# Later transposes of x, two gelus queued earlier, and a last pair finished by VectorE

**Profiler page.** The page is one execution under the profiler, slowest core; times in us unless marked ns, Lnnn a source line. Parts: engine busy times, 40 slices in busy tenths (PEclk is TensorE's granted clock), DMA queues, the critical chain, the costliest instruction groups (busy, mean ns, idle before and its releaser), DMA issues.

```text
span 1303.3 us, 20308 instructions; the slowest of 8 cores (1295.4 to 1303.3 us)
## 1 busy us (share of the span) xinstructions
PE 1249.5 (96%) x6028; PEld 558.4 (43%) x6028; DVE 1055.5 (81%) x1459; ACT 817.2 (63%) x1298; POOL 276.7 (21%) x328
## 2 busy tenths in 40 slices
PE   3999999999999999999999999999999999999996
PEld 1444444444434344434444444444444444444442
DVE  6876787778777988988888898898988989889671
ACT  3778677874667757464664847657476574755640
POOL 3030022101212222312222131212312123121211
PEclk9999999999999999989999999999999999999999
DMA  9999399944696558657475565847568366583544
GB/s 288 327 304 309 117 292 316 295 130 151 200 243 136 115 114 142 123 100 131 93 134 107 93 122 102 154 91 123 118 109 157 82 123 118 112 142 63 90 69 60
DMA packets 258011, 198.50 MB, mean 152 GB/s; under 512 B 212336, under 2 KB 220528, under 8 KB 257648
## 3 DMA queue, kind: packets, MB, share of 16 engines
q0 software_dynamic: 36992, 118.51, 35.1%
q1 hardware_dynamic: 220912, 78.71, 30.7%
HBM read 105.96 MB, written 41.94 MB: 113 GB/s over the span
## 4 chain that ended last, share of the span: by engine, by line
PE 62%; DVE 18%; DVEq 5%; issue 5%; ACT 5%; DMA 4%; POOL 1%; SPq 0%; ACTq 0%; POOLq 0%
PE pp L1222 23%; PE pa L693 14%; PE pp L1230 11%; PE pp L1255 8%; PE pp L1237 4%; DVE u L891 3%; DVE ta L896 3%; ACT qx2o L1042 2%; DVE u L875 2%; DMA w2f<-wq 2%; DVE ks L515 1%; DVEq L517 1%; PE pp L1218 1%; PE pt L655 1%; DVE u L249 1%
## 5 line engine op out<-in xcount | busy, mean ns | idle before, releaser
L1222 PE MATMUL pp<-w1t,xf 128*128 128x512 fp8e4 x2048 | 456.0, 381 | 0.0
L693 PE MATMUL pa<-xrf,wqt 128*128 128x512 bf16 x1536 | 343.6, 384 | 5.6 <-DVE ks L515 2.9
L1222 PEld LDWEIGHTS pp<-w1t,xf 128*128 128x128 f16 x2048 | 195.8, 98 | 243.5 <-issue 18.6
L693 PEld LDWEIGHTS pa<-xrf,wqt 128*128 128x128 bf16 x1536 | 150.5, 99 | 186.1 <-issue 16.2
L1042 ACT ACTIVATE qx2o<-u,cst,st_s 128x1024 f16<-128x1024 f32 x128 | 151.3, 1228 | 75.2 <-DVEq L903 75.2
L1015 ACT ACTIVATE h<-pp,st_d 128x1024 bf16<-128x1024 f32 x128 | 140.9, 1101 | 80.8 <-PE pp L1222 79.1
L1255 PE MATMUL pp<-w2f,qx2f 128*128 128x512 fp8e4 x768 | 168.7, 382 | 7.1 <-DMA qx2f<-qx2o 4.7
L875 DVE SCALAR_TENSOR_TENSOR u<-h,ta,g 128x1024 f32<-128x1024 bf16 x128 | 160.9, 1309 | 10.0 <-ACT qx2o L1042 9.4
L1024 ACT ACTIVATE sqj<-h 128x1024 bf16<-128x1024 bf16 x128 | 135.3, 1057 | 18.9 <-ACT h L1015 0.4
L891 DVE SCALAR_TENSOR_TENSOR u<-u,ta,bl 128x4096 f32<-128x4096 f32 x32 | 143.5, 4484 | 2.8 <-issue 0.4
L896 DVE TENSOR_REDUCE ta<-u 128x1 f32<-128x4096 f32 x32 | 141.3, 4417 | 2.4 <-issue 0.4
(11 more groups left out here) (158 smaller groups left out, 1331.0 us busy)
## 6 DMA issues: line engine op xcount, KB each, us to landing
wst<-w POOLq DMA_DIRECT2D x44, 512.0 KB, 7.7
w2f<-w POOLq DMA_DIRECT2D x32, 512.0 KB, 13.2
out<-xb POOLq DMA_DIRECT2D x31, 512.0 KB, 4.1
xb<-x POOLq DMA_DIRECT2D x28, 512.0 KB, 4.9
xb<-x SPq DMA_DIRECT2D x27, 512.0 KB, 8.1
at_scr<-atb SPq DMA_DIRECT2D x16, 512.0 KB, 8.2
out<-of POOLq DMA_DIRECT2D x32, 256.0 KB, 5.8
out<-eab POOLq DMA_DIRECT2D x32, 256.0 KB, 5.7
```

Source lines behind the costliest of these rows:

```text
L693: mm = t.matmul(PS[3 * (s % 2) + q][:, :], WQT[:, 3 * j + q, c, :], XRF[:, i % 2, c, :], start=(c == 0), stop=(c == 7))
L1222: mm = t.matmul(o[2 * (q % 2) + h], XF1H[:, r, k, :], W1T[:, k, 1024 * q + 512 * h:1024 * q + 512 * (h + 1)], start=False, stop=(k == 7))
```

**Timings so far.**

| what | value |
|---|---|
| time, median of 3 runs | 1304.38 us |
| the profiled execution, its own time | 1305.49 us |
| its span on the slowest core | 1303.3 us |
| spans of the eight cores | 1295.4 to 1303.3 us |
| TensorE busy | 1249.5 us, 96% |
| VectorE busy | 1055.5 us, 81% |
| ScalarE busy | 817.2 us, 63% |
| GpSimd busy | 276.7 us, 21% |
| plain stores of 512 KB (31), issue to landing, median | 4.1 us |
| accumulating stores of 256 KB (64), the same | 5.7 and 5.8 us |
| VectorE, scaled addition of one 128x512 half | 0.75 us |

**Reference program.**

```python
x = L0_attn_x                              # (8, 4096, 1024)
xn = layernorm(x)
# attention part
q, kv, a = split(rmsnorm(xn) * gamma @ w_qkva.T)
a = sigmoid(a)
attn = q * scan(kv_t = a_t * kv_(t-1) + kv_t)    # along the sequence
# ffn part, act_quant: 8-bit rows; weight_quant: -1, 0, 1
h = act_quant(layernorm(xn)) @ weight_quant(w1).T + b1
h = gelu(h)                                # 4096 wide
h = act_quant(layernorm(h)) @ weight_quant(w2).T + b2
out = x + attn + h
```

**Patch.** The four transposes of a group move from slots 5 and 6 to slots 5, 6 and 7 (each one or two products later), and ScalarE's copies move with them. In the first cycle of the second part one gelu and its square go ahead of the quantisation of tile 1; in the second cycle one more goes ahead of a ScalarE step of the first layernorm. The last pair holds its x tiles, with the attention added, in their buffers; VectorE adds the second product there and SyncE stores the halves plainly. Its third quarter starts with the 20 contraction blocks whose weights need no restoring, and the other 12 follow after the fourth step.

```diff
-AHEAD = ((3, 4), (1, 2), (2, 2), ...
+AHEAD = ((3, 4), (1, 3), (2, 2), ...
...
 # ScalarE, attention part
-                    second_turn = s == 7 or (1 <= i < NG - 1 and j == 6)
-                    if second_turn:
+                    middle = 1 <= i < NG - 1
+                    if s == 7:
                         xr_out(m0 + 1)
+                    if middle and j == 6:
+                        xr_out(m0)
+                    if middle and j == 7:
+                        xr_out(m0 + 2)
+                        xr_out(m0 + 3)
                     if s >= 1:
                         atb(s - 1)
-                    if 1 <= i < NG - 1 and j == 5:
-                        xr_out(m0)
-                    if second_turn:
+                    if middle and j == 6:
+                        xr_out(m0 + 1)
+                    if s == 7:
                         xr_out(m0 + 2)
                         xr_out(m0 + 3)
...
 # TensorE, attention part: after product q of the slot, transposes of tile m
                     if 1 <= i < NG - 1 and j == 5:
-                        turn = {0: (m0,), 2: (m0 + 1,)}
+                        turn = {2: (m0,)}
                     if 1 <= i < NG - 1 and j == 6:
-                        turn = {0: (m0 + 2,), 1: (m0 + 3,)}
+                        turn = {0: (m0 + 1,), 2: (m0 + 2,)}
+                    if 1 <= i < NG - 1 and j == 7:
+                        turn = {0: (m0 + 3,)}
...
 # GpSimd: tiles 30 and 31 are added but not stored, and not accumulated
-                    g.wait_ge(s_add, n + 1)
-                    g.dma_start(rows(out_h, n), XS[s]).then_inc(s_xo[s], 16)
+                    if n < NTL - 2:
+                        g.wait_ge(s_add, n + 1)
+                        g.dma_start(rows(out_h, n), XS[s]).then_inc(s_xo[s], 16)
...
 # SyncE, LAST = ((30, 0), (31, 0), (30, 1), (31, 1))
+                for k, (n, half) in enumerate(LAST):
+                    sync.wait_ge(s_fin, k + 1)
+                    h = slice(512 * half, 512 * (half + 1))
+                    sync.dma_start(rows(out_h, n)[:, h], XS[x_slot(n)][:, h]).then_inc(s_last, 16)
+                sync.wait_ge(s_last, 16 * 4)
...
 # VectorE
+                def finish(n, half, bank, step):
+                    h = slice(512 * half, 512 * (half + 1))
+                    v.wait_ge(s_m2, m2(NP - 1, step))
+                    v.wait_ge(s_d2, n + 1)
+                    v.wait_ge(s_add, n + 1)
+                    v.scalar_tensor_tensor(XS[x_slot(n)][:, h], bank, ST_D2[:, n % 4:n % 4 + 1],
+                                           XS[x_slot(n)][:, h], A.mult, A.add).then_inc(s_fin, 1)
...
                     if P == NP - 1:
+                        qa, qb, qc, qe = banks(P)
+                        finish(30, 0, qa, 2)
+                        finish(31, 0, qb, 4)
+                        finish(30, 1, qc, 3)
+                        finish(31, 1, qe, 8)
                         break
...
 # ScalarE, second part, first cycle
                 first(3, 0)
-                round2(1, 0)
-                round2(1, 1)
                 first(3, 1)
-                round2(1, 2)
-                round2(1, 3)
+                for c in range(4):
+                    round2(1, c)
                 act_r1(sc, 4)
...
                     if P == NP - 1:
-                        out11(P)
-                        out21(P)
-                        direct12(P)
-                        direct22(P)
                         break
...
 # TensorE, second product
+                def part(P, out, r, half, ks, fresh, last):
+                    for k in ks:
+                        if k == ks[0] or k % 8 == 0:
+                            t.wait_ge(s_qt[k // 8], 16 * (2 * P + r + 1))
+                        mm = t.matmul(out, QX2F[:, r, k, :], W2T[:, k, 512 * half:512 * (half + 1)],
+                                      start=(fresh and k == ks[0]), stop=(last and k == ks[-1]))
+                    return mm
...
+                    if P == NP - 1:
+                        part(P, a, 0, 0, range(32), True, True).then_inc(s_m2, 1)
+                        part(P, c, 0, 1, range(KW, 32), True, False)
+                        part(P, b, 1, 0, range(32), True, True).then_inc(s_m2, 1)
+                        t.wait_ge(s_b12, KW // KT)
+                        part(P, c, 0, 1, range(KW), False, True).then_inc(s_m2, 1)
+                        part(P, e, 1, 1, range(32), True, True).then_inc(s_m2, 1)
                         return
```

More of the change, by code:

```diff
@@ L72 @@
 SUM_SLOT = (20, 46)
+LAST = ((30, 0), (31, 0), (30, 1), (31, 1))
 NP = NTL // 2
 KW = 12
+KT = 3
 ND = 5
-AHEAD = ((3, 4), (1, 2), (2, 2), (2, 2), (2, 2), (2, 2))
+AHEAD = ((3, 4), (1, 3), (2, 2), (2, 2), (2, 2), (2, 2))
 STEADY = (1, 1)
@@ L197, in build_program @@
         s_xo = [SEM(f"s_xo{r}") for r in range(4)]
+        s_fin = SEM("s_fin")
+        s_last = SEM("s_last")
         s_g2l = SEM("s_g2l")
@@ L783, in b_gpsimd @@
                 add_store(3)
-                for P in range(NP):
+                for P in range(NP - 1):
                     a, b = 2 * P + 2, 2 * P + 3
[L786 to L802, removed]
-                        accumulate(2 * P, 0, s_of11, OF[:, :], s_acc11)
-                        accumulate(2 * P, 1, s_of12, EA, s_acc12)
+                    rsd(a)
+                    if P == 0:
+                        accumulate(2 * P, 0, s_of11, OF[:, :], s_acc11)
+                    if a + 2 < NTL:
+                        add_store(a + 2)
+                    if a + 5 < NTL:
+                        next_x(a + 5)
+                    if P >= 1:
+                        accumulate(2 * P, 0, s_of11, OF[:, :], s_acc11)
+                    rsd(b)
+                    if b + 2 < NTL:
+                        add_store(b + 2)
+                    accumulate(2 * P, 1, s_of12, EA, s_acc12)
+                    if b + 5 < NTL:
+                        next_x(b + 5)
                     accumulate(2 * P + 1, 0, s_of21, OF[:, :], s_acc21)
                     accumulate(2 * P + 1, 1, s_of22, EB, s_acc22)
[L807 to L810, removed]
+                g.wait_ge(s_acc11, 16 * (NP - 1))
+                g.wait_ge(s_acc12, 16 * (NP - 1))
+                g.wait_ge(s_acc21, 16 * (NP - 1))
+                g.wait_ge(s_acc22, 16 * (NP - 1))
             def b_sync(sync):
@@ L912, in weight_sums @@
                 def weight_sums(out, x, y, done):
-                    for k in range(0, KW, 3):
-                        v.tensor_tensor(out[:, k:k + 3, :], x[:, k:k + 3, :], y[:, k:k + 3, :],
+                    for k in range(0, KW, KT):
+                        v.tensor_tensor(out[:, k:k + KT, :], x[:, k:k + KT, :], y[:, k:k + KT, :],
                                         A.subtract, saturate=False).then_inc(done, 1)
@@ L1245, in second @@
                         t.wait_ge(s_wsgn, 64)
[L1246 to L1257, removed]
+                    if P < ND:
+                        for step, out, r, half in ((2, a, 0, 0), (3, c, 0, 1), (4, b, 1, 0), (8, e, 1, 1)):
+                            part(P, out, r, half, range(32), True, True).then_inc(s_m2, 1)
+                        return
+                    if P == NP - 1:
[5 more added lines that the diff above has]
+                        part(P, e, 1, 1, range(32), True, True).then_inc(s_m2, 1)
                         return
@@ L1267, in second @@
                             if p == 0:
-                                t.wait_ge(s_t1, KW // 3)
+                                t.wait_ge(s_t1, KW // KT)
                             mm = product(e, S1, T1, True, True)
@@ L1273, in second @@
                             if p == 0:
-                                t.wait_ge(s_t2, KW // 3)
+                                t.wait_ge(s_t2, KW // KT)
                             mm = product(b, S2, T2, False, True)
@@ L1285, in second @@
                             if p == 0:
-                                t.wait_ge(s_t3, KW // 3)
+                                t.wait_ge(s_t3, KW // KT)
                             mm = product(b, S3, T3, False, True)
@@ L1296, in second @@
                             if p == 0:
-                                t.wait_ge(s_t4, KW // 3)
+                                t.wait_ge(s_t4, KW // KT)
                             product(b, A22, T4, False, False)
```

**Forecast.** The prediction took TensorE as the bound, busy 1249.5 of 1303.3 us. Gains of 7 + 8 + 4 + 2.5 = 21.5 us, less 1.5 for new waits, gave 1284 us, range 1277 to 1296.

**Effect.** New time over old: 0.986, so faster.

The changed kernel takes 1285.96 us (median of 5 runs, 1284.44 to 1305.59) against 1304.38 us: a ratio of 0.986, 95% interval 0.9844 to 0.9876, or 18.4 us (1.4%) less. The forecast was 1284 us. In some runs, the profiled execution of the changed kernel among them, the cores of one die are disturbed (there two cores took 1301.3 and 1303.9 us at a clock of 0.974, the other six 1277.1 to 1282.1 us at 0.994 to 0.999), so the ratios and the ranges of the experiments leave such runs out, and the rows of after are those of core 3, the core whose rows of before are shown above: 1303.3 us then, 1281.8 us now.

What follows compares the result with a forecast made beforehand.

Steps and rivals of the forecast that it cites:

- only TensorE's idle time and clock: Whole kernel: TensorE, busy 1249.5 of 1303.3 us, sets the time, so only its idle time and clock can give anything.
- The transposes: Attention part: 7.7 us of waiting for VectorE's normalised tile and 2.7 us of lower clock; 7 of about 11 us gained.
- back at the scan: Attention part, two products later: VectorE is 13.08 of 15 us busy, so some of the transposes' wait should return.
- The fear that ScalarE would copy the last tile out too late: Next group's first product: six waits of 2.5 us, each with 2.7 us of lower clock, 31 us; 1320 us, slower 0.03.
- The gelus: Second part: moving gelus ahead removes waits of 2.5 and 2.4 us and the clock loss behind each; 8 of about 10.
- The order of the last pair: Last pair: 20 of 32 products run earlier, 4.4 us, covering the 4.7 us wait for the second row's transposes; 4 taken.
- The end: After the last product: VectorE's 0.75 us and a plain store should take some 6 us instead of 8.7; 2.5 saved.
- The give-back: Whole kernel: 1.5 us subtracted from the summed gain of 21.5 us for new waits.
- the lower clock behind each gelu wait: Second part: a clock loss behind each of the two gelu waits, 3.2 us at 0.60 in one, removed with them.

**Why the prediction was right, and which of its terms were not.**

**The cause of the gain.** The change saves 18.4 us (1304.38 to 1285.96 us) because TensorE stands idle less, for transposed tiles in the attention part and for a transposing DMA in the last pair, and because the last store ends sooner. Each part was undone alone: with the last pair as before the kernel took 1296.41 us, so the last pair brings 10.4 us; with the transposes as before it took 1292.09 us, so they bring 6.1 us. What is left, about 2 us, is the share of the two gelu moves, and with both undone the kernel took 1288.02 us, 2.1 us more. The main cause is the last pair, 10.4 of 18.4 us: about half of that is the wait for the DMA and the lower clock behind it, and half the time from the last product to the end, 8.7 us before and 3.5 after.

**That only TensorE's idle time and clock can give anything was right.** On core 3, from the second product of pair 2 to that of pair 14, 662.3 us before and 662.2 us after, nothing moved. The gain lies where TensorE waited, in the attention part, the first cycles and the last pair, and in the stretch behind its last product, where not TensorE but the last store sets the time.

**The transposes: right in size, but for where the rest stayed.** The forecast took 7 of some 11 us (its terms, 7.7 us of waiting and 2.7 of lower clock, make 10.4), because VectorE, 13.08 of 15 us busy there, would give some of the wait back at the scan. Measured 6.1 us. The waits of the transposes on core 3 fell from 7.7 to 3.1 us. Nothing came back at the scan (2.9 us before, 3.0 after); what is left stands at the transposes themselves, 2.1 us of it in one wait with a clock of 0.89 behind it. The fear that ScalarE would copy the last tile out too late, which was to end at 1320 us, did not come true: TensorE waited 0.3 us for such a copy.

**The gelus: the step that failed.** The prediction said that moving each gelu ahead removes its wait and the clock loss behind it, and took 8 of about 10 us. Measured: about 2 us for both (0.9 to 2.1 by the times; about 3 us by the traces, in the stretch from the start of the second part to the second product of pair 2), and 0.5 us for the first move alone (1286.48 us without it) and 0.5 to 0.9 us for the second (1286.42 and 1286.84 us). On core 3 TensorE did get past the first gelu without waiting, 4.3 us earlier, and then stood 3.5 us, with 1.7 us of lower clock behind it (32 products took 8.77 us in place of 7.08), for the next gelu that ScalarE keeps behind a quantisation. That quantisation starts when VectorE's chain has its scale (rows of ScalarE on core 3, before and after; the time in brackets is ScalarE's own wait):

```profile
498.16 1.24 ACT L1042 ACTIVATE qx2o<-u,cst,st_s 128x1024 f16<-128x1024 f32 x1 [1.66 <-DVEq L903]
```

```profile
491.23 1.24 ACT L1069 ACTIVATE qx2o<-u,cst,st_s 128x1024 f16<-128x1024 f32 x1 [5.18 <-DVEq L917]
```

The second part began at 391.9 and 385.2 us, so VectorE got there 106.2 us after its beginning in the one and 106.0 us in the other, busy for 92.1 and 93.1 us of the 106: the gelu moves did not make VectorE's chain any shorter, and it was now the later one. Before, ScalarE waited 1.66 us for it and TensorE not at all; after, ScalarE waited 5.18 us and TensorE 3.51. The same holds 60 us on, at ScalarE's step of the first layernorm, 167.0 us after the beginning before and 166.6 after. So the two waits of before were not two prices to be added. They are the places where one chain caught up with TensorE, and if one is taken away the next becomes longer: with the first gelu put back its wait of 2.43 us returned and the 3.5 us one vanished (core 3), with the second put back only 1.03 of its 2.5 us returned (core 2). That VectorE's chain is the limit there is shown by these shifts; no run that makes the chain itself shorter was made.

**The order of the last pair: right.** The forecast was that 20 products of 0.22 us, 4.4 us, cover the wait of 4.7 us for the second row's transposes, and took 4 us. The 128 products now run in 27.79 us without a gap; with the new order and the old stores they did so on six cores, and two were left with 0.65 and 0.75 us of waiting. The share of the order is what the stores leave of 10.4 us, 5.0 us by the medians, and 5.0 us by the traces of core 3. That it came to 5.0 and not 4 has a part that the forecast put at nothing: the lower clock behind the wait. On core 3 there was none, and the wait of 4.7 us was longer than on any other core (2.6 to 4.5 us); but with the last pair as before, a core that waited 2.9 us lost some 1.5 us more to a clock of 0.83.

**The end: right in its mechanism, half its size.** The forecast took some 6 us from the last product to the end in place of 8.7, a gain of 2.5: VectorE's 0.75 us, 4.1 us for the store, the median of GpSimd's plain stores of 512 KB, and so 1.1 us for the steps between. Measured 3.5 us, a gain of 5.2: the steps between took 0.3 us, VectorE 0.75 and the last store 2.4, from its issue to the end of the span. The cause is shown by a run: with the old copies and stores put back the 8.7 us returned and the kernel took 1291.39 us. The plain stores from SyncE have half the bytes and landed in 2.1 us:

```profile
out<-of POOLq DMA_DIRECT2D x30, 256.0 KB, 5.8
out<-eab POOLq DMA_DIRECT2D x30, 256.0 KB, 5.2
out<-xb SPq DMA_DIRECT2D x4, 256.0 KB, 2.1
```

These are DMA issues on core 3, after (form, queue, count, size, median us from issue to landing). The last accumulating store of before took longer than its median, from 1296.13 to the span's end at 1303.3, 7.2 us, and ScalarE's end and GpSimd's issue lay 0.6 us apart; VectorE's end and SyncE's issue lie 0.07 us apart. In the Trainium skill, "DMA: Bandwidth & Descriptors", section "Issuing engine by pattern", simple loads and stores are put on SyncE, whose path is called generally faster than GpSimd's. The trace agrees, with 2.1 us against 5.2 and 5.8, though how much of that is the path and how much the accumulation no run here separates.

**The total was right because two errors met, and that was luck.** 1284 us was forecast, 1285.96 us measured. The gelus were over by 6 us and the transposes by 0.9; against that the order and the stores together were under by 3.9 us (6.5 forecast, 10.4 measured), and 1.5 us had been given back for new waits. The give-back was the right thought in the wrong size: it was charged to the whole, and it belonged to the gelus, which lost most of their gain.

**What to carry to other kernels.**

Two waits of the busiest engine for the same kind of producer may be one limit seen twice: before their lengths are added, measure how late the producer's chain stands after a common starting point, and see whether the change moves that chain at all. Undo the parts of a change one by one and also together, for parts that share a limit each show little alone. At the very end of a kernel every step counts in full, so take the price of the last store by its own queue, size and kind, and from the last such store rather than from a median.

**What was not expected of the hardware.**

The clock behind a wait is not a fixed price. With both gelu moves undone, core 2 waited 2.46 us ahead of the first second product and took 29.39 us for its 128 products, while core 3 of the same run waited 2.49 us and took 27.79 us, its full pace:

```profile
441.39 27.79 PE L1269 MATMUL pp<-w2f,qx2f 128*128 128x512 fp8e4 x128 [2.49 <-ACT h L1042]
```

So 1.6 us hang on the same wait on one core and nothing on another; of the eight cores four took 27.79 us and four 29.39 to 30.60. The full pace was no lasting gain where VectorE's chain was the limit: core 3 then waited 1.26 us for a gelu in the second cycle, where core 2 did not wait. The forecast had counted the lower clock behind each gelu wait as if it always came.
